# A split product taken as three banks instead of two, with the variance matmuls inside the first convolution

## What was changed

For each chunk the deviations and the product with `W` were four matmuls into two banks: a high-weight and a low-weight matmul for either parity, on an operand that pairs a high with a low part. Now they are three into three banks: one per parity with the high weights, and one with the low parts of the `W` weights for both parities on the unpaired high part. ScalarE copies the third bank to memory (`u_lo`), and GpSimd adds it to the product in place. The variance matmuls of a chunk are issued between the two halves of the first convolution instead of behind it, and ScalarE's root stands ahead of the emptying of the convolution's bank. SyncE issues the pairing copies ahead of the stores of the same chunk. At the start, the first image is loaded in halves from two queues, the small matrices in three loads, and VectorE's split of the convolution weights comes behind the group statistics.

```diff
-            load_x(0, 0)
+            for h in range(2):
+                sp.dma_start(half_of_x0(0, h)[0], half_of_x0(0, h)[1]).then_inc(x0_in[h], 16)
             for n in range(2):
                 sp.dma_start(w_f[n], conv_w[n]).then_inc(s_convw[n], 16)
...
+                        pair_up(it, k)
                         store(t_t, t_view, it, k, t_out)
-                        pair_up(it, k)
                         if k % CPI == CPI - 1 and not last:
                             load_x(it * UNROLL + k // CPI + UNROLL, k // CPI)
...
-            def conv(bank, src_hi, src_lo, n_conv, first, count, back):
+            def conv(bank, src_hi, src_lo, n_conv, first, count, back, between=None):
 
 
 
...
                 last = 2 * 3 * 3 - 1
                 n = 0
                 for a, b, blk in spans:
+                    if n and between:
+                        between()
                     rows = slice(a - back + blk, b - back + blk)
                     for dx in range(3):
                         for half, src in ((1, src_hi), (0, src_lo), (0, src_hi)):
...
                             n += 1
                 return mm
...
+            def conv1(it, k, between=None):
+                g, c = it * SLOTS + k, k % CPI
+                image = it * UNROLL + k // CPI
+                pe.wait_ge(xn_l, image * CPI + min(c + 2, CPI))
+                need(pe, h_h, g - 1)
+                conv(ps1[k % 2], xn_hi, xn_lo, 0, ODD_START[c], ODD_COUNT[c], 1, between).then_inc(c1_done, 1)
+
             def deviations(it, k):
                 g = it * SLOTS + k
+                n = (k - D_LAG) % 2
                 pe.wait_ge(paired, 64 * (g - D_LAG + 1))
                 need(pe, sq_f_done, g - D_LAG)
-                need(pe, u_done, g - D_LAG)
-                pe.matmul(psE[:, 0:CN], lo_even, pair_hl[:, 0, :], start=True, stop=False)
-                pe.matmul(psE[:, 0:CN], w_even, pair_hl[:, 0, :], start=False, stop=True)
-                pe.matmul(psO[:, 0:CN], lo_odd, pair_hl[:, 1, :], start=True, stop=False)
-                pe.matmul(psO[:, 0:CN], w_odd, pair_hl[:, 1, :], start=False, stop=True).then_inc(d_done, 1)
+                need(pe, u_copied, g - D_LAG)
+                pe.matmul(psE[:, 0:CN], w_even, pair_hl[:, 0, :], start=True, stop=True)
+                pe.matmul(psO[:, 0:CN], w_odd, pair_hl[:, 1, :], start=True, stop=True)
+                pe.matmul(psL[:, 0:CN], wc_lo, t_hi[:, n, :], start=True, stop=True).then_inc(d_done, 1)
 
             def turn(it, last):
...
                 for k in range(SLOTS + (DRAIN if last else 0)):
                     g, c = it * SLOTS + k, k % CPI
                     pair = gn_pair(it, k, last) if k < SLOTS else None
-                    if k + 1 < SLOTS or not last:
-                        conv1(it, k + 1)
+                    within = k + 1 < SLOTS or not last
+                    if within:
+                        conv1(it, k + 1, (lambda: variance(it, k)) if began(it, k, V_LAG) else None)
                     if pair and c == 1:
                         group_mean(*pair)
                     late_d = last and k == SLOTS + D_LAG - 1
                     if late_d:
                         deviations(it, k)
-                    if began(it, k, V_LAG) and k - V_LAG < SLOTS:
+                    if not within and k - V_LAG < SLOTS:
                         variance(it, k)
                     if began(it, k, D_LAG) and k - D_LAG < SLOTS and not late_d:
                         deviations(it, k)
...
             pe.wait_ge(s_zero, FILLED)
-            pe.wait_ge(s_params, 16 * 3)
+            pe.wait_ge(s_params, 16 * 2)
             group_mean(*first_image)
 
             for kv in range(HKV):
                 mm = pe.matmul(psV[:, kv:kv + 1], v_sb[0:KEYS, kv, :], probs[0:KEYS, 0:1], start=True, stop=True)
             mm.then_inc(s_att_ps, 1)
-            pe.matmul(psW[:, 0:P], center_f, wt_bd, start=True, stop=True).then_inc(s_wc_ps, 1)
             group_var(*first_image)
+            pe.wait_ge(s_rest, 16 * 2)
+            pe.matmul(psL[:, 0:P], center_f, wt_bd, start=True, stop=True).then_inc(s_wc_ps, 1)
...
-            for dst, src in ((vec, vecs), (mat, mats[0:6].rearrange("n p m -> p n m")), (v_sb[0:KEYS, :, :], v_keys)):
+            act.dma_start(vec, vecs).then_inc(s_vec, 16)
+            for dst, src in ((group_avg, mats[3]), (v_sb[0:KEYS, :, :], v_keys)):
                 act.dma_start(dst, src).then_inc(s_params, 16)
+            for h in range(2):
+                act.dma_start(half_of_x0(1, h)[0], half_of_x0(1, h)[1]).then_inc(x0_in[h], 16)
+            for n, m in ((0, 3), (4, 6)):
+                act.dma_start(mat[:, n:m, :], mats[n:m].rearrange("n p m -> p n m")).then_inc(s_rest, 16)
             act.dma_start(vt_bd, mats[6]).then_inc(s_vt, 16)
-            act.wait_ge(s_params, 16 * 3)
-            act.wait_ge(s_zero, FILLED)
+            act.wait_ge(s_vec, 16)
+            act.wait_ge(s_eps, 1)
...
+            def root(it, k):
+                g = it * SLOTS + k
+                n = (k - V_LAG) % 2
+                act.wait_ge(v_done, g - V_LAG + 1)
+                need(act, rs_done, g - V_LAG - 1)
+                act.activation(sd_t[:, n, :], psV[:, 0:CN], ACT.Sqrt, bias=eps).then_inc(sd_done, 1)
+
+            def squares(it, k):
+                g = it * SLOTS + k
+                n = (k - D_LAG) % 2
+                act.wait_ge(d_done, g - D_LAG + 1)
+                need(act, sq_l, g - D_LAG - 1)
+                need(act, v_done, g - D_LAG - 1)
+                for half, bank in zip(halves, (psE, psO)):
+                    i = act.activation(sq_f[half, n, :], bank[half, 0:CN], ACT.Square)
+                i.then_inc(sq_f_done, 1)
+                act.wait_ge(sq_f_done, g - D_LAG + 1)
+                act.activation(sq_hi[:, n, :], sq_f[:, n, :], ACT.Copy).then_inc(sq_h, 1)
+                need(act, u_done, g - D_LAG)
+                need(act, wx_done, g - D_LAG - 1)
+                act.activation(u_lo, psL[:, 0:CN], ACT.Copy)
+                for half, bank in ((halves[1], psE), (halves[0], psO)):
+                    i = act.activation(u_t[half, n, :], bank[half, 0:CN], ACT.Copy)
+                i.then_inc(u_copied, 1)
...
                         if k + 1 < SLOTS or not last:
+                            if began(it, k, V_LAG):
+                                root(it, k)
                             evacuate1(it, k + 1)
-                    if began(it, k, V_LAG) and k - V_LAG < SLOTS:
-                        n = (k - V_LAG) % 2
-                        act.wait_ge(v_done, g - V_LAG + 1)
-                        need(act, rs_done, g - V_LAG - 1)
-                        act.activation(sd_t[:, n, :], psV[:, 0:CN], ACT.Sqrt, bias=eps).then_inc(sd_done, 1)
+                    if began(it, k, V_LAG) and k - V_LAG < SLOTS and k >= SLOTS - 1 and last and k != late:
+                        root(it, k)
                     if began(it, k, D_LAG) and k - D_LAG < SLOTS:
-                        n = (k - D_LAG) % 2
-                        act.wait_ge(d_done, g - D_LAG + 1)
-                        need(act, sq_l, g - D_LAG - 1)
-                        need(act, v_done, g - D_LAG - 1)
-                        need(act, wx_done, g - D_LAG - 1)
-                        for half, bank in zip(halves, (psE, psO)):
-                            i = act.activation(sq_f[half, n, :], bank[half, 0:CN], ACT.Square)
-                        i.then_inc(sq_f_done, 1)
-                        act.wait_ge(sq_f_done, g - D_LAG + 1)
-                        act.activation(sq_hi[:, n, :], sq_f[:, n, :], ACT.Copy).then_inc(sq_h, 1)
-                        for half, bank in ((halves[1], psE), (halves[0], psO)):
-                            i = act.activation(u_t[half, n, :], bank[half, 0:CN], ACT.Copy)
-                        i.then_inc(u_done, 1)
+                        squares(it, k)
+                    if last and k == late:
+                        root(it, k)
...
                         split(t_lo, t_t, t_hi, t_h, g - T_LAG, (k - T_LAG) % 2, t_l)
+                    if began(it, k, V_LAG) and k - V_LAG < SLOTS:
+                        n = (k - V_LAG) % 2
+                        pool.wait_ge(u_copied, g - V_LAG + 1)
+                        pool.tensor_tensor(u_t[:, n, :], u_t[:, n, :], u_lo, ALU.add).then_inc(u_done, 1)
...
-            group_stats(0, 0, 0)
-            group_aggregate(*first_image)
-            split_weights(0)
-            group_deviation(*first_image)
...
+            group_stats(0, 0, 0)
+            group_aggregate(*first_image)
+            group_deviation(*first_image)
             dve.wait_ge(s_att_ps, 1)
             dve.tensor_copy(att, psV[:, 0:HKV]).then_inc(s_att, 1)
             dve.wait_ge(s_att, 1)
...
             dve.tensor_scalar(b2att, att, bnc[:, 3:4], None, ALU.add).then_inc(s_bnc, 1)
             dve.wait_ge(s_bnc, 8)
             group_coef(*first_image)
+            split_weights(0)
             split_weights(1)
```

(78 more changed lines are left out.)

## The computation

```python
x = x + conv_block(_gn(x))            # two 3x3 convolutions, batch norms, residual
t = _to_tokens(x)                     # 32 images, 56 x 56 tokens, 64 channels
t = t + attn(_ln_t(t))                # reduces to a constant per head
t = t + ffn(_ln_t(t))

def ffn(x):                           # gamma, beta: batch norm over all tokens
    Wx = einsum('bti,hi->bth', x, W)
    Wx = batch_norm(Wx)
    y_t = sigmoid(Wx_t + y_(t-1) @ V.T)   # scan over the tokens of an image

def _ln_t(v):                         # eps = 1e-05
    m = mean(v, axis=-1, keepdims=True)
    s = var(v, axis=-1, keepdims=True)
    return (v - m) / sqrt(s + eps)
```

## Baseline

| | |
|---|---|
| runs | 1231.34, 1231.24, 1229.58 us; median 1231.24 us |
| profiled execution | 1231.7 us, span in the profile 1229.9 us |
| busy, share of the span | PE 1154.0 us (94%), ACT 903.5 us (73%), DVE 865.9 us (70%), POOL 754.5 us (61%) |
| chain that ended last | PE 83%, POOL 9%, DVE 3% |
| granted TensorE clock | 0.973 of full speed, mean |

### Its profile

One profiled execution on the slowest core, in us unless ns is written; L12 is line 12 of the kernel. 1 busy time (PEld: TensorE's weight loads), 2 busy tenths in 40 slices (PEclk: granted clock), 3 DMA queues, 4 the chain that ended last, 5 costly groups with the idle time before them and its releaser, 6 DMA issues.

```text
span 1229.9 us, 21146 instructions
## 1 busy us (share of the span) xinstructions
PE 1154.0 (94%) x6017; PEld 1090.0 (89%) x6017; DVE 865.9 (70%) x1254; ACT 903.5 (73%) x1825; POOL 754.5 (61%) x690
## 2 busy tenths in 40 slices
PE   5999999999999999999999999999999995999860
PEld 4999999999999999999999999999999994655540
DVE  5476767676767666676667666666676777998768
ACT  3688888888888888888878878787888863776530
POOL 3566666666666666666666666666666651069991
PEclk9999999999999999999999999999999997999985
DMA  9366666766666666668686868686866459849997
GB/s 146 74 127 129 124 135 126 135 132 128 131 128 131 127 130 128 131 129 182 129 183 127 183 128 183 130 182 128 183 130 157 103 107 282 321 151 364 419 392 297
DMA packets 404172, 207.67 MB, mean 169 GB/s; under 512 B 359904, under 2 KB 393600, under 8 KB 402048
## 3 DMA queue, kind: packets, MB, share of 16 engines
q1 hardware_dynamic: 402976, 206.37, 71.4%
q10 hardware_dynamic: 1120, 0.50, 0.2%
HBM read 78.35 MB, written 77.07 MB: 126 GB/s over the span
## 4 chain that ended last, share of the span: by engine, by line
PE 83%; POOL 9%; DVE 3%; issue 2%; DMA 1%; ACT 1%; SPq 0%; POOLq 0%; DVEq 0%
PE bank L539 69%; POOL wxA L845 5%; PE bank L633 3%; POOL wxB L845 2%; PE bank L556 2%; PE bank L564 2%; PE bank L565 2%; PE bank L567 2%; PE bank L566 2%; PE bank L557 2%; DVE wxB L1047 1%; DMA wxB<-t_scratch 1%; POOL extra L845 1%; DMA work<-x 1%; ACT wxA L758 1%
## 5 line engine op out<-in xcount | busy, mean ns | idle before, releaser
L539 PE MATMUL bank<-operands 128*128 128x392 f32 (+2 forms) x4608 | 875.0, 347 | 2.0 <-POOL operands L783 2.0
L539 PEld LDWEIGHTS bank<-operands 128*128 128x128 f32 x4608 | 843.7, 189 | 9.0 <-issue 2.4
L1000 DVE RECIPROCAL extra<-extra 128x392 f32<-128x392 f32 x128 | 332.3, 2596 | 253.2 <-ACT extra L719 253.2
L697 ACT ACTIVATE work<-bank,extra 64x56 f32<-64x56 f32 (+2 forms) x192 | 110.1, 573 | 167.9 <-PE bank L539 167.0
L798 POOL TENSOR_TENSOR operands<-work,operands 128x392 fp32r<-128x392 f32 x128 | 132.5, 1035 | 130.6 <-DVE operands L968 130.6
L798 POOL TENSOR_TENSOR operands<-extra,operands 128x392 fp32r<-128x392 f32 x128 | 132.2, 1033 | 120.3 <-ACT operands L730 120.0
L790 POOL TENSOR_TENSOR operands<-work,operands 128x392 fp32r<-128x392 f32 (+1 forms) x128 | 126.4, 988 | 100.5 <-ACT operands L697 100.5
L810 POOL TENSOR_TENSOR work<-extra 128x392 f32<-128x392 f32 x128 | 123.3, 964 | 31.4 <-DVE extra L1000 30.1
L732 ACT ACTIVATE extra<-bank 64x392 f32<-64x392 f32 x256 | 126.3, 493 | 4.6
L727 ACT ACTIVATE extra<-bank 64x392 f32<-64x392 f32 x256 | 125.5, 490 | 5.1 <-PE bank L567 3.5
L783 POOL TENSOR_TENSOR operands<-work,operands 128x392 fp32r<-128x392 f32 x128 | 120.4, 962 | 12.3 <-ACT operands L681 12.3
(11 more groups left out here) (105 smaller groups left out, 1114.1 us busy)
## 6 DMA issues: line engine op xcount, KB each, us to landing
operands<-operands SPq DMA_DIRECT2D x512, 98.0 KB, 2.2
work<-x SPq DMA_DIRECT2D x64, 392.0 KB, 6.2
t_scratch<-work SPq DMA_DIRECT2D x256, 98.0 KB, 2.7
wx_scratch<-work SPq DMA_DIRECT2D x64, 392.0 KB, 5.8
wxB<-wx_scratch SPq DMA_DIRECT2D x9, 1568.0 KB, 12.6
wxA<-wx_scratch SPq DMA_DIRECT2D x7, 1568.0 KB, 6.8
wxB<-t_scratch SPq DMA_DIRECT2D x14, 784.0 KB, 11.4
wxA<-t_scratch SPq DMA_DIRECT2D x14, 784.0 KB, 9.4
```

The source lines that it names most:

```text
L539: mm = pe.matmul(o[:, a - first:b - first, :], wk[:, n_conv, half, blk, dx, :], src[:, rows, dx:dx + W], start=(n == 0), stop=(n == last))
L697: i = act.activation(dst, src, ACT.Relu, scale=bnc[part, 0:1], bias=bnc[part, 1:2])
L1000: dve.reciprocal(rs_t[:, n, :], sd_t[:, n, :]).then_inc(rs_done, 1)
```

## Expected

TensorE was taken to bound the chunks, busy for all of 30.50 us per image. 1231 - 23 (matmuls) - 3 (start) + 6 (5 us waiting, 1 us drain) = 1211 us, range 1202 to 1224.

## On the chip

New time over old: 0.9975, so close to no change.

The changed kernel takes 1227.44 us (median of 12 runs, 1226.45 to 1232.04) beside 1231.1 us before on the same chips; the ratio is 0.9975, 95% interval 0.9967 to 0.9983. It is faster by a quarter of a percent by that ratio, 3.7 us between the two medians, where 20 us were forecast.

The account below looks back on a forecast made before the run.

Parts of the forecast that it names:

- The removed matmul: Chunks: one matmul less in each of 128 chunks, 0.18 us each, all on the path: 23 us saved.
- The order of SyncE's queue: Pairing copies queued ahead of a chunk's stores: the prediction has no term for it.
- Late squares: ScalarE about 1 us late in turns preparing the next image, squares late for the earlier variance: 0.15 us per image, 5 us.
- the 0.8 us by which the kernel would have become slower: Preparing turns: late ScalarE holding TensorE over 0.8 us per image, say 1 us, gives about 1238 us; slower: chance 0.07.
- The estimate of ScalarE's load: Per image, one more 0.53 us copy per chunk takes ScalarE from about 25.1 to 27.2 us.
- on average both still fit: Over an image's period of 29.8 us, ScalarE at 27.2 us and GpSimd at 23.1 us have room.
- The start: Kernel start: VectorE's weight split, 0.42 + 0.96 us, leaves the chain; other reorderings give about as much: 3 us saved.
- The drain: Kernel end: the new sum stands in GpSimd's queue, 1 us added.

## Afterwards

### Why the prediction was wrong

The forecast was 1211 us (1202 to 1224) by the sum 1231 - 23 (128 matmuls less at 0.18 us) - 3 (start) + 6 (5 us of waits for late squares, 1 us in the drain). The measured time is 1227.4 us. "Waits" are here, in the chunks from 44 to 990 us, the distances between starts of TensorE's matmuls beyond the usual ones, added up.

**The main cause of the outcome.** TensorE's work did shrink by 128 x 0.179 = 23 us, but 17 us came back as waits in the chunks, from two separate limits. One is the order in which SyncE queues a chunk's pairing copies (four small copies that the deviations matmuls wait for) and its stores. The other is ScalarE's added copy of the third bank, with the variance matmuls moved forward. With either one taken away alone, the other still costs 14 us of waits or more:

| time (median) | with ScalarE's copy of the third bank | without it |
|---|---|---|
| pairing copies queued first | 1227.4 us | 1226.5 us |
| stores queued first | 1224.2 us | 1211.2 us |

On the chips of these runs the kernel before took 1230.3 to 1231.3 us.

The first limit, the order in SyncE's queue: with the copies first, they come right behind the load of a later image's x once per image; the last of them is issued 0.8 us later after the deviations than before and lands 0.8 us later after its issue (3.54 for 2.70 us), 1.6 us together, and the spare time had been 1.4 us (medians). Put into the old kernel alone, this order costs 8.3 us. The second limit, ScalarE's added copy, makes the squares late: ScalarE prepares the next image in two of the four turns of an image, and in the second of them the remainder of the squares was ready 5.36 us after the convolution's end with the copy (stores first) and 4.7 us without, where the variance, in its new place, wants it at 5.35 us. Each of the two is enough to lose most of the gain, and with both away 20 of the 23 us show. The place of the variance belongs to the second limit: with the copy kept and the stores first, putting the variance back behind the convolution gave 1218.6 us in place of 1224.2.

**The removed matmul: right.** The count fell by 128, and the distance between matmuls that do not wait stayed 0.18 us.

**The order of SyncE's queue: the step that failed.** The prediction's sum has terms for the matmul, the start, the late squares and the drain, and none at all for queueing the pairing copies ahead of the stores, which it so put at nothing. The trace had what was needed: the load of x issued once per image just ahead, a slow issue of whatever comes behind it, and the deviations beginning only 1.4 us after the landing in that turn (median; 0.13 us at the least). In the result, about 12 of the 17 us are waits for these copies. The Trainium skill, in "DMA: Bandwidth & Descriptors", section "Queues, rings and completion order", says that SyncE owns one row of rings and that on each DMA engine descriptors are consumed in ring order. The traces fit this: behind the full load of x the last copy took 3.54 us to land, and 2.20 us when that load was cut to a twenty-eighth. Whether the copies stood behind the load's descriptors or shared the DMA engines with it, no run here separates.

**Late squares: right mechanism, and mis-sized once the first limit is gone.** The prediction said that ScalarE would come about 1 us late in the turns in which it prepares the next image, and that the variance matmuls, moved half a convolution forward, would then wait for the squares. In the second of these turns ScalarE began to empty the convolution's bank 0.04 us after that convolution's end before and 0.72 us after it in the changed kernel (medians). The prediction allowed 5 us, and 5 us were measured. That match is luck: with the stores queued first, so that TensorE is no longer held up at the copies, these waits are 13 us; without ScalarE's copy as well they are nearly gone. 13 us are 0.4 us per image, nearly three times the 0.15 us allowed, and still under the 0.8 us by which the kernel would have become slower. The trace before the change shows how little room there was: in that turn the remainder of the squares was ready 5.01 us after the convolution's end, and the variance came at 7.57 us. Moving the variance to 5.35 us leaves about 0.3 us of these 2.6, before any pass is added. The estimate of ScalarE's load, 27.2 us per image, was close to the 26.75 us of the profile; that "on average both still fit" did not decide anything.

**The start: wrong.** 3 us were forecast, because VectorE's split of the weights leaves the chain and, with no row behind it, because the other reorderings should help as much again. The split did leave it, but the chain became longer: ScalarE first issues all its loads and only then takes the root that VectorE's constants need, and these now stand ahead of the group statistics. The chain that ended last, changed kernel (start, duration, what):

```profile
8.07 0.91 ACTq L676
...
9.07 1.28 ACT L680
10.36 0.49 ACT extra L680 x2
...
10.87 0.18 DVE extra L944
...
11.83 1.89 DVE work L902 x4
...
21.69 13.95 PE bank L550 x72
```

The constants are not all of it. The second half of the first image, one parity of which is loaded from ScalarE's queue, landed only at 11.97 us, where the whole image had landed at 9.88 us before. The last two of the four statistics passes (L902) need that half, so without the constants ahead of them they could have ended at about 13.0 us (an estimate from these times), beside 13.71 us as it was and 11.88 us before.

The first convolution starts at 21.69 us, where it started at 20.22 us before. The 1.5 us were made good by the clock, which the prediction had no term for: the same 72 matmuls took 13.95 us in place of 15.38. In the windows view from 20 to 44 us (before, then after) the granted clock is 0.93 before, where 3.4 us of that stretch were granted at the half level (1.2 GHz), and 1.00 after, the full level (2.4 GHz). Ahead of the first convolution TensorE had been idle for 2.01 us before and for 0.97 us after. The deviations of the first chunk begin at 42.3 us in both kernels.

```profile
20.00:44.00 24.00, 23.78 (x122) 23.25 (x123) 10.05 (x32) 11.81 (x22) 8.00 (x10) 0.93 0.43 68
20.00:44.00 24.00, 23.03 (x125) 21.97 (x124) 13.51 (x39) 12.85 (x23) 9.46 (x10) 1.00 0.41 61
```

**The drain: 1 us allowed, nothing measured** (24.36 us before, 24.35 us after).

**What stays open.** With the stores first and the variance behind the convolution again, and both added passes kept, the kernel took 1218.6 us with 6.5 us of waits; with both passes left out as well it took 1212.6 us with 1.7 us. Which part belongs to ScalarE's copy and which to GpSimd's sum was not told apart in that order. And 23 us less work with 17 us of waits would leave the chunks 6 us shorter; they are 4.3 us shorter in the profiled executions. The rest is spread, for the most part, over distances between starts that exceed the usual one by less than 0.06 us each; what causes them is not shown.

### What to carry to other kernels

When an engine that is busy all the time is given less work, look for each of its waits at the spare time of whoever feeds it, in the turn where that is smallest, and not at average busy shares: here a ScalarE that was busy for 87% of the time and a copy with 1.4 us of spare time in its landing were enough to take 17 of 23 us back. When undoing one suspect only moves the wait elsewhere, do not clear the suspect; run the corner with both away, and the corners with one of each. And the place of a small copy in a queue is part of its cost: let a transfer that nobody waits for stand behind a big load, and the copy that someone waits for behind that.

### What was not expected of the hardware

The issue of a copy that stands right behind a big load takes longer itself: 1.98 us (median of 28 images; 2.25 us in the wait shown) in place of 0.5 to 0.6 us on SyncE, before any time to landing. And a stop of TensorE costs more than the idle time shown: the second matmul after it started 0.28 us after the first in place of 0.18 us in all 27 stops of the changed kernel's chunks that lasted longer than 0.06 us, 0.1 us for each stop.
